# Two stacked layers, attention and a linear recurrence, on one core: norm statistics on ScalarE, a third score stack, one mixture tile, key-value products on VectorE, and new instruction orders

## The edit

It does these things:

- **Norm statistics.** `norm1` and the statistics behind `x2` leave VectorE. ScalarE makes them in new turns `mean1` and `mean2`: one pass with an accumulated output for minus the mean, one squaring pass with that as bias, and an accumulated sum of squares. `hsq` is two half passes with accumulated outputs, and `var_h` on VectorE is gone. POOL gets the scalar op that makes the variance, ahead of each of the powers `rstd1`, `rstd2`, `rstd_h`. In `var_a` and `heads` the scale moves into ScalarE's square and epsilon into one more column of the reduced tile, so that their scalar ops on VectorE are gone.
- **Three score stacks** instead of two; stack n waits for the scores of item n-3.
- **One `mixed` tile** instead of two; also one `rr`, `ctxn` in the tile of `ctxq`, `fn` in that of `nrm_h`.
- **`kv` on VectorE** instead of POOL, same operands.
- **New orders** for all five engines and new banks.

```diff
-        mixed = two("mixed", [128, 5, 2, NT])
+        mixed = sb("mixed", [128, 5, 2, NT])
-        q_stack = two("q_stack", [128, UNITS, T], BF16)
-        k_stack = two("k_stack", [128, UNITS, T], BF16)
+        q_stack = several(3, "q_stack", [128, UNITS, T], BF16)
+        k_stack = several(3, "k_stack", [128, UNITS, T], BF16)
...
-                        if n >= 2:
-                            sp.wait_ge(s_score_t, (n - 1) * UNITS)
+                        if n >= 3:
+                            sp.wait_ge(s_score_t, (n - 2) * UNITS)
...
-                    act.activation(flat(hsq[:, :, :]), bank("ht", n)[:, 0:T], ACT.Square).then_inc(s_hsq, 1)
+                    for j in range(2):
+                        ins = act.activation(junk[0][:, j * 128:(j + 1) * 128], bank("ht", n)[:, j * 128:(j + 1) * 128], ACT.Square,
+                                             accum_out=hss[p][:, j:j + 1])
+                    ins.then_inc(s_hsq, 1)
...
+                if op == "mean1":
+                    act.wait_ge(s_x1, n + 1)
...
+                    act.activation(junk[1][:, :], x1[n % 4][:, :], ACT.Identity, scale=-1.0 / E, accum_out=mean_r[p][:, :]).then_inc(s_mean1, 1)
+                    act.wait_ge(s_mean1, n + 1)
...
+                    act.activation(junk[1][:, :], x1[n % 4][:, :], ACT.Square, bias=mean_r[p][:, :], accum_out=ss_r[:, :]).then_inc(s_ss1, 1)
...
                 if op == "rstd1":
+                    pool.wait_ge(s_ss1, n + 1)
+                    pool.tensor_scalar(var_r[:, :], ss_r[:, :], 1.0 / E, EPS, ALU.mult, ALU.add).then_inc(s_var1, 1)
                     pool.wait_ge(s_var1, n + 1)
...
-                if op == "norm1":
-                    dve.wait_ge(s_x1, n + 1)
-                    dve.bn_stats(stats[:, :], x1[n % 4][:, :]).then_inc(s_norm1, 1)
-                    dve.wait_ge(s_norm1, 2 * n + 1)
-                    dve.bn_aggr(mean_r[p][:, :], stats[:, :]).then_inc(s_norm1, 1)
...
-                    dve.tensor_scalar(var_r[:, :], mean_r[p][:, 1:2], EPS, None, ALU.add).then_inc(s_var1, 1)
...
+                if op == "kv":
+                    dve.wait_ge((s_v_low, s_v_high)[part][p], dma(n))
+                    dve.wait_ge(s_rk_sb, n + 1)
...
+                    dve.tensor_copy(v_rep[p][:, states, :, 0], s0(n, part)).then_inc(s_s0, 1)
+                    dve.tensor_tensor(v_rep[p][:, states, :, 1:NT], v_rep[p][:, states, :, 1:NT],
+                                      rk[p][:, 1, None, :, 0:NT - 1].broadcast_to([128, 4, 2, NT - 1]), ALU.mult).then_inc(s_kv, 1)
```

More of the change, by code:

```diff
@@ L265, in build @@
         ctxq = sb("ctxq", [128, 16, 2, D0])
-        ctxn = sb("ctxn", [128, T])
+        ctxn = ctxq
         res = two("res", [128, T])
-        hsq = sb("hsq", [128, 2, 128])
-        hss = sb("hss", [128, 2])
+        hss = two("hss", [128, 2])
         var_h = sb("var_h", [128, 2])
@@ L272, in build @@
         nrm_h = sb("nrm_h", [128, 2, 128])
-        fn = sb("fn", [128, T])
+        fn = nrm_h
         hid = sb("hid", [128, 2, T])
@@ L318, in build @@
         kk2 = sb("kk2", [128, 2, NT])
[L319 removed]
+        rr = sb("rr", [128, E])
         y = sb("y", [128, E])
+        pe_tab = y
         yo = two("yo", [128, E])
@@ L338, in build @@
+        (s_centred, s_dev, s_sqa, s_var, s_rstd, s_nrm, s_back, s_qkvn, s_qk, s_v, s_high, s_left, s_middle, s_low,
          s_v_padded, s_scored, s_top, s_guard_high, s_guard, s_guard_T, s_guard_c) = (sem("s_a_" + n) for n in (
-             "centred dev sqa ssa var rstd nrm back qkvn qk v high left middle parts "
+             "centred dev sqa var rstd nrm back qkvn qk v high left middle low "
              "v_padded scored top guard_high guard guard_T guard_c").split())
-        (s_score_t, s_probs, s_sum, s_sums, s_sums_T, s_rden, s_ctxq, s_ctxq_T, s_ctxn, s_wo, s_res, s_hturn, s_hsq, s_hss, s_hvar, s_hrstd, s_hnrm,
+        (s_score_t, s_probs, s_sum, s_sums, s_sums_T, s_rden, s_ctxq, s_ctxq_T, s_ctxn, s_wo, s_res, s_hturn, s_hsq, s_hvar, s_hrstd, s_hnrm,
@@ L343, in build @@
          s_hback, s_fn, s_ffn1, s_gelu, s_ffn2, s_x1, s_table) = (sem("s_h_" + n) for n in (
-             "score_t probs sum sums sums_T rden ctxq ctxq_T ctxn wo res turn sq ss var rstd nrm back fn ffn1 gelu ffn2 x1 table").split())
-        (s_norm1, s_edge1, s_var1, s_rstd1, s_xh1, s_xh1_T, s_xt1, s_sx1, s_xx1, s_maa1, s_tanh1, s_maa2, s_mix, s_mixed0, s_mixed1, s_mixed2,
+             "score_t probs sum sums sums_T rden ctxq ctxq_T ctxn wo res turn sq var rstd nrm back fn ffn1 gelu ffn2 x1 table").split())
@@ L509, in _ @@
                         for e in range(2):
-                            mm = pe.matmul(pair(op, n, part)[:, 2 * e + j, :], q_stack[p][64 * e:64 * e + TOP_ROWS, part, j * 128:(j + 1) * 128],
-                                           k_stack[p][64 * e:64 * e + TOP_ROWS, part, :], start=True, stop=True)
+                            mm = pe.matmul(pair(op, n, part)[:, 2 * e + j, :], q_stack[n % 3][64 * e:64 * e + TOP_ROWS, part, j * 128:(j + 1) * 128],
+                                           k_stack[n % 3][64 * e:64 * e + TOP_ROWS, part, :], start=True, stop=True)
                     mm.then_inc(s_scored, 1)
@@ L529, in _ @@
                         for e in range(2):
-                            mm = pe.matmul(pair(op, n, part)[:, 2 * e + j, :], k_stack[p][64 * e:64 * e + GUARD_ROWS, unit, j * 128:(j + 1) * 128],
-                                           q_stack[p][64 * e:64 * e + GUARD_ROWS, unit, :], start=True, stop=True)
+                            mm = pe.matmul(pair(op, n, part)[:, 2 * e + j, :], k_stack[n % 3][64 * e:64 * e + GUARD_ROWS, unit, j * 128:(j + 1) * 128],
+                                           q_stack[n % 3][64 * e:64 * e + GUARD_ROWS, unit, :], start=True, stop=True)
                     mm.then_inc(s_score_t, 1)
@@ L563, in _ @@
                     pe.wait_ge(s_ctxn, n + 1)
-                    pe.matmul(bank("wo", n)[:, 0:T], w("Wo"), ctxn[:, :], start=True, stop=True).then_inc(s_wo, 1)
+                    pe.matmul(bank("wo", n)[:, 0:T], w("Wo"), ctxn[:, :, :, :].rearrange("p g s d -> p (g s d)"), start=True, stop=True).then_inc(s_wo, 1)
                 if op == "h_turn":
@@ L617, in _ @@
                     for half in range(2):
-                        mm = pe.matmul(bank("dec", n)[0:ND, 0:NT], w("decay_w1", half * ND, ND), mixed[p][:, MIX_W, half, :], start=half == 0, stop=half == 1)
+                        mm = pe.matmul(bank("dec", n)[0:ND, 0:NT], w("decay_w1", half * ND, ND), mixed[:, MIX_W, half, :], start=half == 0, stop=half == 1)
                     mm.then_inc(s_dec1, 1)
@@ L751, in _ @@
                         act.wait_ge(s_wo, n)
-                    act.activation(ctxn[:, :], bank("ctx_t", n)[:, 0:T], ACT.Copy).then_inc(s_ctxn, 1)
+                    act.activation(ctxn[:, :, :, :].rearrange("p g s d -> p (g s d)"), bank("ctx_t", n)[:, 0:T], ACT.Copy).then_inc(s_ctxn, 1)
                 if op == "hsq":
```

178 lines of the change are left out of this document (95 added, 83 removed), and 162 rows, old and new, of tables (BANKS, ORDER).

## The computation

```python
# layer 0: cross attention, 16 heads of 8
q, kv = layer_norm(x + pos), layer_norm(ctx + pos)        # over the 128 channels
Q, K, V = split(q @ Wq), split(kv @ Wk), split(kv @ Wv)
ctx = softmax(Q @ K.T / sqrt(8)) @ V                      # 256 x 256 scores a head
r = ctx @ Wo + q
x = gelu(layer_norm(r) @ W1 + b1) @ W2 + b2 + r           # then turned: 128 steps of 256 channels
# layer 1: recurrence, 32 heads of 8
xn = ln(x); sx = shift(xn) - xn
mix = tanh((xn + sx * maa_x) @ maa_w1) @ maa_w2           # five mixtures
w, k, v, r, g = ...                                       # from xn + sx * (maa_stack + mix)
for t in steps:                                           # s: 8 x 8 state a head
    a = k_t[:, None] * v_t[None, :]
    out_t = r_t @ (u * a + s);  s = a + w_t * s
x = x + head_norm(out) * silu(g) @ Wo.T
x = x + sigmoid(xr @ Wr.T) * (relu(xk @ Wk.T) ** 2 @ Wv.T)  # xk, xr: ln(x) with a shift
```

## The kernel as it stood

| | |
|---|---|
| median of 3 runs | 382.35 us (381.9 to 382.7) |
| the profiled execution | 383.16 us |
| its span | 381.4 us |
| instructions | 6560 |
| TensorE clock granted, mean | 0.905 of 2.4 GHz |

### One profiled run, no edit

The page is one execution under the profiler, slowest core; times in us unless marked ns, Lnnn a source line. Parts: engine busy times, 40 slices in busy tenths (PEclk is TensorE's granted clock), DMA queues, the critical chain, the costliest instruction groups (busy, mean ns, idle before and its releaser), DMA issues.

```text
span 381.4 us, 6560 instructions
## 1 busy us (share of the span) xinstructions
PE 289.6 (76%) x2324; PEld 195.3 (51%) x2324; DVE 288.5 (76%) x484; ACT 195.6 (51%) x380; POOL 139.0 (36%) x108
## 2 busy tenths in 40 slices
...
GB/s 255 291 66 116 95 2 23 65 27 58 2 99 109 57 74 69 31 111 23 77 1 128 0 52 50 108 18 1 16 2 139 2 90 34 15 124 0 0 17 28
...
## 3 DMA queue, kind: packets, MB, share of 16 engines
...
q10 hardware_dynamic: 432, 3.75, 2.5%
...
## 4 chain that ended last, share of the span: by engine, by line
issue 26%; PE 20%; POOL 19%; DVE 16%; ACT 7%; DMA 7%; SPq 4%; POOLq 0%; DVEq 0%; ACTq 0%
POOL hrs L926 11%; DVE top L989 6%; POOL v_rep L915 4%; PE bank L456 3%; DMA W<-in_weights 3%; PE bank L542 3%; SPq L419 3%; PE pair L530 2%; POOL rkp L907 2%; PE bank L607 2%; DMA q_stack<-guard_t 1%; PE pair L510 1%; PE bank L463 1%; POOL rstd_o L937 1%; DVE mixed L1076 1%
## 5 line engine op out<-in xcount | busy, mean ns | idle before, releaser
L989 DVE TENSOR_REDUCE top<-pair 128x4 f32<-128x1024 f32 x64 | 75.8, 1218 | 12.7 <-PE pair L510 12.6
L741 ACT ACTIVATE probs<-pair 128x1024 f32<-128x1024 f32 x64 | 62.7, 1024 | 15.7 <-PE pair L530 13.5
L926 POOL TENSOR_TENSOR hrs<-hvar,mhalf 128x32 f32<-128x32 f32 x8 | 48.5, 6062 | 44.5 <-DVE hvar L1117 44.5
L915 POOL TENSOR_TENSOR v_rep<-v_rep,rk 128x1016 f32<-128x1016 f32 x16 | 39.8, 2485 | 0.0
L1097 DVE TENSOR_TENSOR_SCAN st<-decay,v_rep 128x1024 f32<-128x1024 f32 x16 | 39.2, 2456 | 0.1
L510 PE MATMUL pair<-k_stack,q_stack 62*128 62x256 bf16 x256 | 27.4, 306 | 15.2 <-DVE top L989 9.4
L456 PE MATMUL bank<-mixed,W 128*128 128x128 f32 x256 | 36.7, 295 | 1.7 <-DVE mixed L1076 1.5
L542 PE MATMUL bank<-probs,v_pad 128*32 128x256 f32 x512 | 35.5, 401 | 0.8 <-ACT probs L741 0.8
L456 PEld LDWEIGHTS bank<-mixed,W 128*128 128x128 f32 x256 | 33.2, 204 | 5.6 <-issue 5.2
L530 PE MATMUL pair<-q_stack,k_stack 64*128 64x256 bf16 x256 | 25.2, 294 | 6.4 <-DMA q_stack<-guard_t 3.6
L885 POOL TENSOR_TENSOR rstd_h<-var_h,mhalf 128x2 f32<-128x2 f32 x8 | 6.0, 744 | 62.7 <-DVE var_h L1020 62.6
...
## 6 DMA issues: line engine op xcount, KB each, us to landing
v_rep<-values SPq DMA_DIRECT2D x16, 511.5 KB, 5.6
...
```

Source lines behind the costliest of these rows:

```text
L741: act.activation(flat(probs[(n * UNITS + part) % PROBS][:, :, :]), flat(pair("scores", n, part)[:, :, :]), ACT.Exp, scale=SCORE_SCALE).the ...
L915: pool.tensor_tensor(v_rep[p][:, states, :, 1:NT], v_rep[p][:, states, :, 1:NT], rk[p][:, 1, None, :, 0:NT - 1].broadcast_to([128, 4, 2, N ...
L926: pool.tensor_tensor(hrs[:, :, :].rearrange("p h g -> p (h g)"), hvar[:, :], mhalf[:, :], ALU.pow).then_inc(s_hrs, 1)
L989: dve.tensor_reduce(top[p][:, :, :, part].rearrange("p j e -> p e j"), pair("top", n, part)[:, :, :].rearrange("p (e j) t -> p e j t", e=2 ...
```

## Forecast, written ahead of the run

VectorE and TensorE, near their limits and feeding each other, were taken as the bound. Start -3, stacks -6.5, middle -6, end -3, last norm +1, `v_rep` +2 gave -15.5 us: median 366.9 us, range 359 to 374, wider 356 to 383.

## Timing with the edit

Faster: a run takes 7.5% less time than it did.

The changed kernel takes 354.3 us (median of 4 runs, 352.2 to 354.9) where the kernel before takes 382.5 (381.9 to 382.9): ratio 0.925, interval 0.921 to 0.929. The gain is 28 us, and I had forecast 15.5, with a range down to 356. The profiled execution took 353.98 us.

What follows compares the result with a forecast made beforehand.

Steps and rivals of the forecast that it cites:

- Start, -3: At item 0, `dev.0` goes first on VectorE and `back.0` can follow `centre.2`; 3 us saved, bounds 2.3 and 4.4.
- Load of VectorE, net -15 of 288.5: VectorE's busy time: 19.9 us removed, 21.9 added, about 17 of stalls beside POOL's products gone; net -15 us.
- the contention removed: VectorE's instructions with two SBUF operands stand still while POOL's product runs; about 17 us in all, gone with the move.
- ScalarE's passes: Norm statistics as ScalarE activations with accumulated output, taken at 0.5 us each, hidden on average except at the last norm.
- kv's waits, +2: `kv` on VectorE's queue waits for `v_rep` at items 0, 4 and 5; 2 us lost.
- kv blocks VectorE's queue: Rival: VectorE waits for `v_rep` at every item, maxima and mixtures queued behind; 389 us, chance 0.13.
- Three stacks, -6.5: A third stack lets maxima fill VectorE's idle time at 58 to 75 us; 6.5 us saved, bounds 4.7 and 9.4.
- the middle, -6: Between 92 and 342 us, VectorE's lighter load saves 6 of a possible 15 us, since TensorE is at 83%.
- The hole: VectorE's idle time at 58 to 75 us, 1.5 of 17 us worked; four maxima, 4.7 us, were to go in.
- The share of 0.4: In the middle stretch, a us taken off VectorE's load was taken to be worth 0.4 us of time.
- The end, -3 and +1: Last scans start earlier with products on VectorE, 3 us saved; the last norm through ScalarE and POOL costs 1 us.
- VectorE was the only bound: Rival: the whole 15 us of the middle and the whole idle time at 58 to 75 us come out; 352 us, chance 0.07.

Runs made afterwards that it cites:

- edits_only: The changed code under the orders and banks of the kernel before; 385.7 us, ratio 1.004 to the kernel before.
- dve_minus: The changed kernel with VectorE's 16 products of keys and values cut to one column in place of 127; 347.4 us, ratio 0.904 to the kernel before.

## Afterwards

### Why the prediction was wrong, by its own steps

- *Start, -3.* Right: the first maxima are 2.9 us earlier.
- *Load of VectorE, net -15 of 288.5.* Right as a load: 272.5 (-16.0). The product was 1.208 for my 1.2; the copies were 3.8 for 2.7, and the contention removed was 19 us for my 17 (288.5 - 19.9 + 23.1 less 272.5, with my 19.9 for what was removed). ScalarE's passes were 0.60 and 0.70 for my 0.5, since the accumulator is read by an instruction of its own; they stayed hidden.
- *kv's waits, +2.* The wait for `v_rep` is 0.4 us, with 1.8 more for `rk`. The rival "kv blocks VectorE's queue" fell.
- *Three stacks, -6.5, and the middle, -6.* **These are the terms that failed.** I priced each part by itself, "work taken off VectorE alone is worth only part of its size there", and added them up. From the first maxima to the last `attn` stacks and middle should have given 12.5 us, 15.5 with the end's 3, and that stretch gave 31.9 (34.8 - 2.9). The hole took in 5.4 us more of VectorE's work, near the 6.5 of the stacks, so most of the miss is the middle. The runs show in its place that no part has a price apart from the orders. The stack alone gives 0, the products alone 0, all edits with the old orders 0, the orders with the stacks 4; under the orders written for them the products are worth 15, the statistics 11.5. The share of 0.4 for a us of load that I took is no rule: it is 0.7 to 1.1 for added work, and for work removed in place about 0.1 up to the last `attn` and 0.4 to 0.5 with the tail.
- *The end, -3 and +1.* The last norm is 0.6 us longer for my 1. The 3 us ahead of the last scan can't be told apart in its 35. A term is missing: the stretch from the last `attn` is 5.6 us longer. What I had not looked at is the clock there: I took it as before, at 1.00, where after the change it is 0.50 in half of the stretch.
- *The rival "VectorE was the only bound", 352 us*, came nearest, and for the wrong reason. Had VectorE been the only bound, `edits_only` and `dve_minus` would have been 15 us faster each. They gave 0 and, up to the last `attn`, 2.

What stays open: which places of the new orders make the gain, and how the 15 us of the products divide between the queue and the traffic. One rival is untested. The new orders were written for the changed code, and nobody wrote orders for the code before with the same care, so what part of the 28 us better orders alone could give it isn't known; the 4 us are what orders made for other code give it.
